# Rounded one-pass products for attention maxima and scores, 32x32 mask tiles and turned mixing products in an eight-core four-layer kernel

## The chip, the cores and the metric

One Trainium2 chip; the program runs on all 8 cores. Each core computes the shared first four batches and four batches of its own, so there is no exchange between cores. The metric is the device time of the slowest core in microseconds, the median over runs.

## The reference

For a batch of 256 tokens of 128 channels, four residual layers follow each other: a convolution with a graph message step and a gated update, a feed-forward step repeated 30 times, a graph attention, and an attention whose four heads hold four query experts each. Only the last is touched by the change, and the degrees and the normalising of the third beside it:

```python
sx = jnp.einsum('bsh,ndh->bnsd', x, hl_w) + hl_b[None, :, None, :]
pad = sx == 0
q = jnp.einsum('bnsd,neod->bneso', sx, wq)
k = jnp.einsum('bnsd,nod->bnso', sx, wk)
v = jnp.einsum('bnsd,nod->bnso', sx, wv)
causal = jnp.where(jnp.tril(jnp.ones((s, s), bool)), 0.0, -jnp.inf).astype(x.dtype)
scores = jnp.einsum('bnesd,bntd->bnest', q, k) * d ** 0.5 + causal
att = jax.nn.softmax(scores, axis=-1)
qkv = jnp.where(pad[:, :, None], 0.0, jnp.einsum('bnest,bntd->bnesd', att, v))
...
mixed = jnp.einsum('bnsed,bnse->bnsd', out.reshape(b, nh, s, ne, d), gs)
hn = layernorm(mixed + resid, ln_g, ln_b)
...
hx = jax.nn.relu(jnp.where(pm, 0.0, fx @ fc1_w.T + fc1_b))
hx = layernorm(jnp.where(pm, 0.0, hx @ fc2_w.T + fc2_b) + fx, fnorm_g, fnorm_b)
```

with s = 256 tokens, d = 32, four heads, four experts. The graph attention before it sums the rows of a masked attention matrix to degrees.

## The kernel before, in words

The first stage (convolution and the 30-step recurrence, lines 60 to 1024) ends near 437 us of the span. The last stage, the function `attentions`, holds both attentions. Each engine runs its own list of steps, written out by hand in an order of calls (`turn_adj(0)`, `turn_x(0)`, ...); semaphores tie the lists together, and some waits are placed in the lists only to keep two steps off one piece of PSUM. So the order on an engine is fixed, and an engine that waits holds up all that stands behind.

For each of eight images the graph attention turns the normalised input (`normalise` on ScalarE, L1767), projects it, forms attention by head (`score`), weighs it with the adjacency (`weigh` on VectorE), sums degrees (`degree_rows`, then `degrees`, L1246, a product with four columns `head_row`) and multiplies (`result`). VectorE and GpSimd normalise the outcome.

For each of the core's four batches b the last attention follows. `keys_values` and `queries` (L1293) multiply into PSUM; ScalarE copies them out as f32 (`keep_kv` L1861, `keep_q` L1868). The queries' PSUM, `p_m`, is also that of the maxima. The softmax needs the largest score of a query over its keys first: `maxima(b, r, pair)` runs six times a batch (three rounds r, two pairs of heads). It multiplies queries by keys, each head on its 32 rows of the array (L1305), and adds the causal mask with a full 128x128 product of an identity and the constant `below` (L1310); VectorE reduces each round to maxima (`top_of`, L2162), which frees `p_m`. Round 0 has products of 128 columns, rounds 1 and 2 of 256. After the sixth round the maxima are split into two bf16 parts and turned (`turn_maxima`).

`scores(b, n)` runs three times a batch, for pairs of key and query halves. It computes the scores again with keys on the partitions: the mask `above` (L1329, rounds 0 and 2), minus the maxima by 16 small products with `pick` (L1335), plus keys times queries, one f32 product a head (L1339):

```python
for h in range(H):
    last = pe.matmul(p_t[:, h, :], kv[rows(h), b % 2, 0, keys], qT[rows(h), b % 2, :, queries],
                     start=False, stop=True, tile_position=(h * HD, 0), skip_group_check=True)
last.then_inc(s["t_psum"], 1)
```

ScalarE takes the exponents (`exponent`, L1885). `values` (L1348) and `weight_sums` (L1358) multiply with the weights, four heads on four column tiles of the array. Gates follow: `gates`, `gate_parts`, `gate_logits`, `gate_weights`, then `widen_gates` (L1390, into half of the scores' PSUM, `p_t`), `weigh_outputs` on VectorE, `mix` (L1399, L1401; the weighed outputs are the stationary operand, the constant `centre`, which subtracts the mean, moves), a norm whose root is GpSimd's (L2520), `turn_fx` (L1408), two layers (L1413, L1419, L1420), `mix_layers` (L1428), a second norm (L2524), `turn_fout` (L1435), `final_gates` (L1441), and the addition to x on VectorE (L2302).

On VectorE, the end of the first stage holds one step for this stage: a bf16 copy of the identity (L606), in the middle of the start of the recurrence.

Of the kernel before, what the change touches and what calls it, by code (L numbers as in the profile page):

```python
# [12 lines left out]
P = 128  # L13
# [110 lines left out]
def build_constants(pool, c, zeroed, masks):  # L124

    for n in ("w_q", "w_kv", "w_gate", "w_fc"):
# [3 lines left out]
    pool.memset(below[:, :], 0.0).then_inc(masks, 1)  # L130
    pool.memset(above[:, :], 0.0).then_inc(masks, 1)
# [9 lines left out]
    pool.affine_select(out=above[:, :], in_=above[:, :], compare_op=ALU.is_ge, fill=MASKED, base=0,  # L141
                       pattern=[[1, P]], channel_multiplier=-1).then_inc(masks, 1)
# [72 lines left out]
def gated_conv(nc, ctx, d, c, sem, p):  # L215
# [4 lines left out]
    if True:  # L220
# [230 lines left out]
        def vector(dve):  # L451
# [157 lines left out]
            return convolved, passed, candidate, close, closed, next_norm, (ones_done, 4)  # L609
# [476 lines left out]
def attentions(nc, ctx, d, c, out):  # L1086
# [38 lines left out]
    qT, kv = sb("qT", [P, 2, E, N]), sb("kv", [P, 2, 2, N])  # L1125
    top, topT = sb("top", [P, J, H, E]), sb("topT", [P, 2, J * P], BF16)
    outT, prodT = sb("outT", [P, 2, J, E, P]), sb("prodT", [P, J, E, P])
# [13 lines left out]
    def ps(n, s):  # L1141
# [11 lines left out]
             "ex_ready exT_psum exT_ready sx_psum sx_ready nonzero_ready kv_psum kv_ready q_psum q_ready max_psum "  # L1153
             "top_ready top2_half top2_ready topT_psum topT_ready t_psum weighed values_psum out_ready sums_psum "
             "gate_psum sums_gate z_psum z_over z_norm z_sum logits g_top g_low g_exp g_sum g_over g_w g_scaled "
             "gateT_psum gateT_ready wide_psum prod_ready u_psum u_bn u_var u_rstd unit_ready fx_psum fx_ready "
# [37 lines left out]
    def tensor(pe):  # L1194
# [102 lines left out]
        def maxima(b, r, pair):  # L1297
            to, start, count = TOP_ROUNDS[r]
            width = P * (to + 1)
            pe.wait_ge(s["kv_ready"], b + 1)  # L1300
            pe.wait_ge(s["q_ready"], b + 1)
            for e in range(count):
                for k in range(2):
                    h = 2 * pair + k
                    pe.matmul(p_m[:, k, e * width:(e + 1) * width],  # L1305
                              qT[rows(h), b % 2, start + e, to * P:(to + 1) * P], kv[rows(h), b % 2, 0, 0:width],
                              start=e == 0, stop=False, tile_position=(h * HD, 0), skip_group_check=True)

            for k in range(2):
# [785 lines left out]
    def vector(dve):  # L2095
# [209 lines left out]

        weigh(0, 0)
        weigh(0, 1)
        weigh(1, 0)
        weigh(1, 1)
        degrees(0)  # L2310
        weigh(2, 0)
# [397 lines left out]
```

## Time and profile before

| | |
|---|---|
| runs | 676.46, 677.43, 677.81 us (median 677.43) |
| profiled execution | 677.29 us |
| its span on the slowest core (core 5) | 675.0 us; the cores from 669.5 to 675.0 us |
| TensorE | busy 616.5 us (91%) |
| VectorE / ScalarE / GpSimd | 459.3 (68%) / 373.8 (55%) / 347.1 (51%) |

Times in the rows are microseconds from the first instruction of core 5, unless marked ns. PE is TensorE's products, PEld its weight loads, DVE VectorE, ACT ScalarE, POOL GpSimd. A plain f32 product stands in the trace as two records, a product of rounded parts or of bf16 as one. Ends of matmuls are modelled, so the distance between starts tells more than a duration. A few matmul records are missing.

### The profile page before, as it was taken

Reading aid. Unit: us, or ns where it says so; the run is one execution under the profiler, and the core shown is the slowest. Engines: PE = TensorE matmul, PEld = TensorE weight load, DVE = VectorE, ACT = ScalarE, POOL = GpSimd, SP = SyncE. Lnnn points to the kernel's source line nnn. Section 1 sums busy time; section 2 is a strip of 40 time slices with the busy share of each in tenths; the row PEclk is TensorE's granted clock in tenths of the full one; section 3 lists DMA queues with packets and bytes.
Section 4 is the critical chain, followed back from the end, with each engine's and each line's share of the span. In section 5 each row is a group of like instructions: output and inputs, shape, how many; then the busy total and the mean of one; then the engine's idle time right before and its main releaser. Section 6 shows DMA issues by size and latency. Waiting matters only on the chain. (4 is left out here: it accounts for less than half of the span.)

```text
span 675.0 us, 13485 instructions; the slowest of 8 cores (669.5 to 675.0 us)
## 1 busy us (share of the span) xinstructions
PE 616.5 (91%) x4634; PEld 447.3 (66%) x4634; DVE 459.3 (68%) x1509; ACT 373.8 (55%) x1019; POOL 347.1 (51%) x607
## 2 busy tenths in 40 slices
PE   2889999999999999999999999779998999989763
PEld 1778888886677777777777777556675466666452
DVE  4544455448799999999999999716866634553422
ACT  1212323334788888888888898368654532422200
POOL 2450211115699999999999999704854200021300
PEclk9989999997999999999999999979999999996965
DMA  7120001000000000000000000012000000000000
GB/s 202 35 54 17 1 1 32 1 1 0 2 1 2 1 1 1 2 1 2 0 1 2 1 1 1 1 48 61 20 1 1 1 2 1 3 2 9 9 8 9
DMA packets 11192, 9.16 MB, mean 14 GB/s; under 512 B 3061, under 2 KB 10614, under 8 KB 11126
## 3 DMA queue, kind: packets, MB, share of 16 engines
q1 hardware_dynamic: 10624, 8.29, 4.3%
q8 instruction: 39, 0.64, 0.4%
q14 instruction: 27, 0.22, 0.1%
q10 hardware_dynamic: 502, 0.02, 0.0%
HBM read 7.77 MB, written 0.52 MB: 12 GB/s over the span
## 5 line engine op out<-in xcount | busy, mean ns | idle before, releaser
L863 POOL TENSOR_TENSOR r_scale<-r_spread,minus_half 128x2 f32<-128x2 f32 x240 | 169.2, 705 | 32.4 <-DVE r_spread L983 20.2
L60 DVE BATCH_NORM_STATS2 r_bn<-r_h 128x6 f32<-128x256 f32 x240 | 103.7, 432 | 9.2 <-ACT r_h L926 3.7
L926 ACT ACTIVATE r_h<-r_h 128x256 f32<-128x256 f32 x240 | 98.4, 410 | 0.0
L869 POOL TENSOR_SCALAR r_h<-r_h,r_scale 128x128 f32<-128x128 f32 x210 | 78.8, 375 | 0.0
L965 DVE TENSOR_SCALAR r_h<-r_h,r_scale 128x128 f32<-128x128 f32 x240 | 73.4, 306 | 1.6 <-POOL r_scale L863 1.6
L906 PE MATMUL c_gate<-ffn_w,r_hT 128*128 128x128 f32 x384 | 68.3, 300 | 0.0
L906 PEld LDWEIGHTS c_gate<-ffn_w,r_hT 128*128 128x128 f32 x384 | 50.0, 190 | 11.5
L983 DVE TENSOR_SCALAR r_spread<-r_bn 128x2 f32<-128x2 f32 x240 | 51.5, 215 | 0.1
L2162 DVE TENSOR_REDUCE t_top<-t_maxima 128x4 f32<-128x1024 f32 (+1 forms) x24 | 29.4, 1225 | 32.1 <-PE t_maxima L1310 32.0
L83 POOL TENSOR_TENSOR rstd<-var,minus_half 128x2 f32<-128x2 f32 x24 | 17.5, 730 | 56.4 <-DVE var L77 56.4
L2520 POOL TENSOR_TENSOR t_u_rstd<-t_u_var,minus_half 128x8 f32<-128x8 f32 x4 | 6.7, 1669 | 69.0 <-DVE t_u_var L2239 69.0
L922 ACT ACTIVATE r_t<-c_gate 128x256 f32<-128x256 f32 x92 | 35.2, 383 | 11.9 <-PE c_gate L906 4.6
L207 PE MATMUL c_conv<-g_h1u,g_w2u 128*128 128x256 f32 x136 | 40.5, 298 | 0.0
L208 PE MATMUL c_conv<-g_h1r,g_w2u 128*128 128x256 f32 x136 | 39.3, 289 | 0.0
L209 PE MATMUL c_conv<-g_h1u,g_w2r 128*128 128x256 f32 x136 | 39.2, 288 | 0.0
L1885 ACT ACTIVATE t_weights<-t_scores 128x1024 f32<-128x1024 f32 x24 | 23.4, 1021 | 28.2 <-PE t_scores L1339 28.2
L978 DVE SCALAR_TENSOR_TENSOR r_h<-r_t,c_gate 128x256 f32<-128x256 f32 x92 | 37.0, 402 | 0.0
L906 PE MATMUL c_conv<-ffn_w,r_hT 128*128 128x128 f32 x192 | 34.7, 304 | 0.0
L2102 DVE TENSOR_TENSOR t_weights<-t_att,t_maxima 128x1024 f32<-128x1024 f32 x16 | 19.2, 1218 | 22.4 <-ACT t_att L1796 20.3
L906 PE MATMUL c_nmp<-ffn_w,r_hT 128*128 128x128 f32 x192 | 34.4, 302 | 0.0
L906 PE MATMUL c_dist<-ffn_w,r_hT 128*128 128x128 f32 x192 | 34.2, 300 | 0.0
L892 PE MATMUL c_h<-ident,r_h 128*128 128x128 f32 x160 | 31.2, 276 | 1.9 <-POOL r_h L869 1.9
(344 smaller groups left out, 1554.4 us busy)
## 6 DMA issues: line engine op xcount, KB each, us to landing
g_adj<-in_adj SPq DMA_DIRECT2D x8, 256.0 KB, 3.3
t_adj<-in_adj SPq DMA_DIRECT2D x8, 256.0 KB, 2.7
x<-in_x SPq DMA_DIRECT2D x8, 128.0 KB, 7.0
g_w<-in_conv SPq DMA_DIRECT2D x1, 576.0 KB, 10.8
g_w<-in_conv SPq DMA_DIRECT2D x1, 512.0 KB, 8.5
out<-x SPq DMA_DIRECT2D x4, 128.0 KB, 1.8
g_w<-in_wih SPq DMA_DIRECT2D x1, 384.0 KB, 11.3
w_late<-in_w_late SPq DMA_DIRECT2D x1, 322.0 KB
```

Of the source, the lines that this page charges most:

```text
L60: return dve.bn_stats(six, two_tiles.rearrange("p t d -> p d t"))
L207: pe.matmul(out, su, mu, start=start, stop=False, skip_group_check=True)
L208: pe.matmul(out, su, mr, start=False, stop=False, skip_group_check=True)
L209: return pe.matmul(out, sr, mu, start=False, stop=stop, skip_group_check=True)
L863: pool.tensor_tensor(scale[:, g, :], spread[:, g, :], c["minus_half"][:, 0:TG], ALU.pow)\
L869: pool.tensor_scalar(h[:, g, a, :], h[:, g, a, :], scale[:, g, a:a + 1], 1.0, ALU.mult, ALU.mult)\
L906: last = pe.matmul(bank[:, a, :], hT[:, g, a, :], w[:, :], start=False, stop=True, skip_group_check=True)
L922: act.activation(t[:, g, :, :], source, ACT.Tanh).then_inc(tanh_done, 1)
L926: act.activation(h[:, g, :, :], h[:, g, :, :], ACT.Silu).then_inc(silu_done, 1)
L965: dve.tensor_scalar(h[:, g, a, :], h[:, g, a, :], scale[:, g, a:a + 1], 1.0, ALU.mult, ALU.mult)\
L978: dve.scalar_tensor_tensor(h[:, g, :, :], t[:, g, :, :], 0.01, source, ALU.mult, ALU.add)\
L983: dve.tensor_scalar(spread[:, g, :], bn6[:, g, 2::3], D * LN_EPS, None, ALU.add)\
```

## The change

Of the last stage, the keys and queries get rounded copies (`ku`, `qu`, F32R, which TensorE multiplies as it does the convolution's operands) and the rests (`kr`, `qr`), which GpSimd subtracts. The maxima use the rounded copies alone. The scores use three products of rounded parts, with the four heads innermost, for one f32 product. The masks are added by 32x32 tiles: `below` and `above` hold 32 rows for each of four column blocks, copied to the other three groups of 32 partitions by VectorE. The mixing products have `centre` as the stationary operand and the data as the moving one, and their results are copied by ScalarE and turned back by TensorE. The gates are widened in four products of 256 columns for eight of 128. The degrees are turned instead of multiplied. The normalising of the graph attention goes from ScalarE to VectorE. And the lists of all five engines in this stage are written out in another order, with other waits.

```diff
-    pool.affine_select(out=below[:, :], in_=below[:, :], compare_op=ALU.is_ge, fill=MASKED, base=0,
-                       pattern=[[-1, P]], channel_multiplier=1).then_inc(masks, 1)
+    pool.affine_select(out=below[0:HD, :, :], in_=below[0:HD, :, :], compare_op=ALU.is_ge, fill=MASKED, base=0,
+                       pattern=[[HD, P // HD], [-1, P]], channel_multiplier=1).then_inc(masks, 1)
...
             dve.wait_ge(masks, MASKS)
+            for name in ("below", "above"):
+                for h in range(1, H):
+                    dve.tensor_copy(c[name][h * HD:(h + 1) * HD, :, :], c[name][0:HD, :, :]).then_inc(ones_done, 1)
             dve.tensor_copy(c["ident16"][:, :], ident[:, :]).then_inc(ones_done, 1)
...
         def degrees(i):
-                last = pe.matmul(f1[:, j * H:(j + 1) * H], degT[:, i % 2, j * P:(j + 1) * P], head_row[:, :],
-                                 start=True, stop=True)
+                last = pe.transpose(f1[:, j * P:(j + 1) * P], degT[:, i % 2, j * P:(j + 1) * P], ident[:, :])
...
         def maxima(b, r, pair):
-            pe.wait_ge(s["kv_ready"], b + 1)
-            pe.wait_ge(s["q_ready"], b + 1)
+            pe.wait_ge(s["ku_ready"], b + 1)
+            pe.wait_ge(s["qu_ready"], b + 1)
...
-                              qT[rows(h), b % 2, start + e, to * P:(to + 1) * P], kv[rows(h), b % 2, 0, 0:width],
+                              qu[rows(h), b % 2, start + e, to * P:(to + 1) * P], ku[rows(h), b % 2, 0:width],
...
-            for k in range(2):
-                last = pe.matmul(p_m[:, k, :].rearrange("p (e c) -> p e c", e=count)[:, :, width - P:width],
-                                 ident16[:, :],
-                                 below[:, :].rearrange("p (o c) -> p o c", o=1).broadcast_to([P, count, P]),
-                                 start=False, stop=True, skip_group_check=True)
+            for i in range(P // HD):
+                for k in range(2):
+                    h = 2 * pair + k
+                    last = pe.matmul(p_m[rows(i), k, :].rearrange("p (e c) -> p e c", e=count)[:, :, width - P:width],
+                                     ident16[rows(h), rows(h)],
+                                     below[rows(h), i:i + 1, :].broadcast_to([HD, count, P]),
+                                     start=False, stop=True, tile_position=(h * HD, i * HD), skip_group_check=True)
...
         def scores(b, n):
             pe.wait_ge(s["topT_ready"], b + 1)
+            pe.wait_ge(s["rest_ready"], b * 2 + 2)
             if frm == to:
-                for h in range(H):
-                    pe.matmul(p_t[:, h, :].rearrange("p (e c) -> p e c", e=E), ident16[:, :],
-                              above[:, :].rearrange("p (o c) -> p o c", o=1).broadcast_to([P, E, P]),
-                              start=True, stop=False, skip_group_check=True)
+                for i in range(P // HD):
+                    for h in range(H):
+                        pe.matmul(p_t[rows(i), h, :].rearrange("p (e c) -> p e c", e=E), ident16[rows(h), rows(h)],
+                                  above[rows(h), i:i + 1, :].broadcast_to([HD, E, P]), start=True, stop=False,
+                                  tile_position=(h * HD, i * HD), skip_group_check=True)
...
-            for h in range(H):
-                last = pe.matmul(p_t[:, h, :], kv[rows(h), b % 2, 0, keys], qT[rows(h), b % 2, :, queries],
-                                 start=False, stop=True, tile_position=(h * HD, 0), skip_group_check=True)
+            for k, (key, query) in enumerate(((ku, qu), (kr, qu), (ku, qr))):
+                for h in range(H):
+                    last = pe.matmul(p_t[:, h, :], key[rows(h), b % 2, keys], query[rows(h), b % 2, :, queries],
+                                     start=False, stop=k == 2, tile_position=(h * HD, 0), skip_group_check=True)
...
         def widen_gates(b):
-            for j in range(J):
-                for e in range(E):
-                    last = pe.matmul(p_t[:, 2 + j, e * P:(e + 1) * P], to_head[:, e, :], gateT[:, j * P:(j + 1) * P],
-                                     start=True, stop=True)
+            for e in range(E):
+                last = pe.matmul(p_t[:, 2 + e // 2, (e % 2) * N:(e % 2 + 1) * N], to_head[:, e, :], gateT[:, :],
+                                 start=True, stop=True)
...
         def mix(b):
+            for e in range(E):
+                pe.matmul(f0, centre[:, :], prodT[:, e, :, :], start=e == 0, stop=False, skip_group_check=True)
+            pe.matmul(f0, centre[:, :], resid[:, :], start=False, stop=True, skip_group_check=True)\
+              .then_inc(s["mix_psum"], 1)
+
+        def turn_mix(b):
+            pe.wait_ge(s["mixT_ready"], b + 1)
             for j in range(J):
-                for e in range(E):
-                    pe.matmul(f0[:, j * P:(j + 1) * P], prodT[:, j, e, :], centre[:, :], start=e == 0, stop=False,
-                              skip_group_check=True)
-                last = pe.matmul(f0[:, j * P:(j + 1) * P], resid[:, j * P:(j + 1) * P], centre[:, :], start=False,
-                                 stop=True, skip_group_check=True)
+                last = pe.transpose(f1[:, j * P:(j + 1) * P], mixT[:, j * P:(j + 1) * P], ident[:, :])
             last.then_inc(s["u_psum"], 1)
...
         def mix_layers(b):
             pe.wait_ge(s["fc2_ready"], b + 1)
+            pe.matmul(f1, centre[:, :], fxT[:, :], start=True, stop=False, skip_group_check=True)
+            pe.matmul(f1, centre[:, :], fc2m[:, :], start=False, stop=True, skip_group_check=True)\
+              .then_inc(s["mix2_psum"], 1)
+
+        def turn_layers(b):
+            pe.wait_ge(s["mix2T_ready"], b + 1)
...
         def keep_kv(b):
+            act.activation(ku[:, b % 2, :], a0, ACT.Copy).then_inc(s["ku_ready"], 1)
...
+        def round_q(b):
+            act.wait_ge(s["q_psum"], b + 1)
+            after(act, s["rest_ready"], (b - 1) * 2)
+            after(act, s["t_psum"], (b - 1) * 3)
+            after(act, s["max_psum"], (b - 1) * 6)
+            act.activation(qu[:, b % 2, :, :].rearrange("p e n -> p (e n)"), p_m[:, :, :].rearrange("p a n -> p (a n)"),
+                           ACT.Copy).then_inc(s["qu_ready"], 1)
...
+        def keep_mix(b):
+            act.wait_ge(s["mix_psum"], b + 1)
+            after(act, s["u_psum"], b)
+            act.activation(mixT[:, :], f0, ACT.Copy).then_inc(s["mixT_ready"], 1)
...
+        def rest(b):
+            pool.wait_ge(s["kv_ready"], b + 1)
+            after(pool, s["t_psum"], (b - 1) * 3)
+            pool.tensor_tensor(kr[:, b % 2, :], kv[:, b % 2, 0, :], ku[:, b % 2, :].bitcast(F32), ALU.subtract)\
+                .then_inc(s["rest_ready"], 1)
+            pool.wait_ge(s["q_ready"], b + 1)
+            pool.tensor_tensor(qr[:, b % 2, :, :], qT[:, b % 2, :, :], qu[:, b % 2, :, :].bitcast(F32), ALU.subtract)\
+                .then_inc(s["rest_ready"], 1)
```

In the lists themselves a call or a wait changes its place. Two places matter below. The first is TensorE in the middle of batch 1 of the maxima, from the masked scores (0,2) on; `w_q` marks the queries of batch 2, `t_kv,t_qT` (later `t_ku,t_qu`) into `t_maxima` a round of maxima. Before:

```order
L1329 MATMUL t_scores<-above,ident 128x512 x4
L1335 MATMUL t_scores<-t_topT,pick 128x128 x16
L1339 MATMUL t_scores<-t_qT,t_kv 128x512 x4
L1305 MATMUL t_maxima<-t_kv,t_qT 128x256 x4
L1310 MATMUL t_maxima<-below,ident 128x2x128 x2
L1263 MATMUL t_turned<-ident,t_heads_xn 128x128 x2
L1348 MATMUL t_values<-t_weights,t_kv 32x512 x8
L1319 MATMUL t_turned<-ident,top 128x128 x2
L1293 MATMUL t_maxima<-t_sxT,w_q 128x256 x4
```

Now:

```order
L1338 MATMUL t_scores<-above,ident 32x512 x16
L1344 MATMUL t_scores<-t_topT,pick 128x128 x16
L1349 MATMUL t_scores<-t_qu,t_ku 128x512 x4
L1349 MATMUL t_scores<-t_qu,t_kr 128x512 x4
L1349 MATMUL t_scores<-t_qr,t_ku 128x512 x4
L1298 MATMUL t_maxima<-t_sxT,w_q 128x256 x4
L1274 MATMUL t_turned<-t_heads_xT,w_late 32x256
L1358 MATMUL t_values<-t_weights,t_kv 32x512 x8
L1310 MATMUL t_maxima<-t_ku,t_qu 128x256 x4
L1317 MATMUL t_maxima<-below,ident 32x2x128 x8
```

The queries of the next batch moved from behind the batch's last round of maxima to ahead of its last two rounds, with a head product and the values of batch 0 between them and the round that follows.

The second place is TensorE near the end, from the scores (3,1) to the masked scores (3,2), the last ones. `t_gateT,to_head` is the widening of the gates, `t_fx`, `t_fc1n`, `t_fc2m` are the layers of earlier batches. Before:

```order
L1335 MATMUL t_scores<-t_topT,pick 128x128 x16
L1339 MATMUL t_scores<-t_qT,t_kv 128x512 x4
L1419 MATMUL t_turned<-ones,bias 128x128
L1420 MATMUL t_turned<-t_fc1n,w_fc 128x128
...
L1428 MATMUL t_turned<-centre,t_fxT 128x128
L1428 MATMUL t_turned<-centre,t_fc2m 128x128
...
L1408 MATMUL t_turned<-ident,t_unit 128x128 x2
L1329 MATMUL t_scores<-above,ident 128x512 x4
```

Now:

```order
L1344 MATMUL t_scores<-t_topT,pick 128x128 x16
L1349 MATMUL t_scores<-t_qu,t_ku 128x512 x4
L1349 MATMUL t_scores<-t_qu,t_kr 128x512 x4
L1349 MATMUL t_scores<-t_qr,t_ku 128x512 x4
L1414 MATMUL t_turned<-ident,t_mixT 128x128 x2
L1399 MATMUL t_scores<-t_gateT,to_head 128x256 x4
L1420 MATMUL t_turned<-ident,t_unit 128x128 x2
L1450 MATMUL t_turned<-ident,t_unit 128x128 x2
L1338 MATMUL t_scores<-above,ident 32x512 x16
```

The second layer and the second mixing of batch 1 moved from between these scores to behind them; the widening of batch 2, which stood ahead of the scores (3,1), moved in between.

## Rows read from the trace of the kernel before

**Rows 1.** Windows view: busy us and (instructions) by engine, then granted clock, DMA.

```profile
core 5: us, PE busy (x) PEld busy (x) DVE busy (x) ACT busy (x) POOL busy (x), PEclk, DMA share, GB/s
150.00:437.00 287.00, 282.54 (x1755) 202.08 (x1753) 273.34 (x1021) 239.25 (x754) 251.18 (x462) 0.99 0.01 1
438.50:497.00 58.50, 53.79 (x529) 36.03 (x531) 31.85 (x65) 41.14 (x78) 26.52 (x35) 0.94 0.12 37
497.00:603.60 106.60, 101.04 (x1159) 64.28 (x1158) 58.18 (x128) 39.80 (x68) 20.19 (x25) 1.00 0.01 2
...
626.60:675.00 48.40, 26.94 (x214) 20.65 (x214) 16.02 (x60) 6.83 (x14) 8.31 (x8) 0.67 0.03 9
```

**Rows 2.** Waits of PE, 497 to 603.6 us: total, times, longest.

```profile
PE t_maxima L1305 <- DVE t_top L2162: 1.5, 3, 0.8
```

**Rows 3.** Timeline, one batch's rounds: start, us, engine, line, operation, count [idle before <- releaser].

```profile
553.52 1.13 PE L1305 MATMUL t_maxima<-t_kv,t_qT 32*128 32x256 f32 x8
...
554.59 0.39 PE L1310 MATMUL t_maxima<-below,ident 128*128 128x256 bf16 x2
...
554.82 1.03 PE L1329 MATMUL t_scores<-above,ident 128*128 128x512 bf16 x4
555.02 1.22 DVE L2162 TENSOR_REDUCE t_top<-t_maxima 128x4 f32<-128x1024 f32 x1 [0.89 <-PE t_maxima L1310]
...
555.78 0.40 PE L1335 MATMUL t_scores<-t_topT,pick 32*128 32x128 bf16 x16
...
556.01 1.08 PE L1339 MATMUL t_scores<-t_qT,t_kv 32*128 32x512 f32 x8
...
556.93 1.02 PE L1305 MATMUL t_maxima<-t_kv,t_qT 32*128 32x256 f32 x8
...
557.88 0.39 PE L1310 MATMUL t_maxima<-below,ident 128*128 128x256 bf16 x2
...
558.20 0.62 PE L1269 MATMUL t_turned<-t_heads_xT,w_late 128*32 128x256 f32 x2
```

**Rows 4.** Timeline, a round of 128-column products, and the values behind it.

```profile
547.08 1.16 PE L1305 MATMUL t_maxima<-t_kv,t_qT 32*128 32x128 f32 x16
...
548.18 0.60 PE L1310 MATMUL t_maxima<-below,ident 128*128 128x512 bf16 x2
...
548.71 1.07 PE L1348 MATMUL t_values<-t_weights,t_kv 128*32 128x512 f32 x8
```

**Rows 5.** Timeline, products of rounded parts in the convolution stage.

```profile
140.96 0.27 PE L208 MATMUL c_gate<-g_w1r,g_xTu 128*128 128x128 f32 x1
...
141.07 0.28 PE L209 MATMUL c_gate<-g_w1u,g_xTr 128*128 128x128 f32 x1
...
146.05 0.28 PE L208 MATMUL c_conv<-g_h1r,g_w2u 128*128 128x256 f32 x1
...
146.16 0.28 PE L209 MATMUL c_conv<-g_h1u,g_w2r 128*128 128x256 f32 x1
```

**Rows 6.** Lines, 497 to 603.6 us: names, shapes, count | busy us, mean ns | idle.

```profile
L1868 ACT ACTIVATE t_qT<-t_maxima 128x1024 f32<-128x1024 f32 x3 | 3.1, 1024 | 3.5 <-PE t_maxima L1293 3.5
L2511 POOL TENSOR_TENSOR t_yg<-t_yn,wide 128x256 f32<-128x256 f32 x4 | 2.9, 725 | 5.3 <-DVE t_yn L2130 5.3
...
L1846 ACT ACTIVATE t_exT<-t_turned 128x256 f32<-128x256 f32 x3 | 1.1, 382 | 3.2 <-PE t_turned L1275 3.2
```

**Rows 7.** Timeline, VectorE's one copy for the last stage.

```profile
148.32 0.22 DVE L606 CAST ident<-ident 128x128 bf16<-128x128 f32 x1
```

**Rows 8.** Timeline, last batch: its first and last scores, a widening, the last addition.

```profile
603.64 1.03 PE L1329 MATMUL t_scores<-above,ident 128*128 128x512 bf16 x4
...
625.47 1.08 PE L1339 MATMUL t_scores<-t_qT,t_kv 32*128 32x512 f32 x8
...
642.76 3.78 PE L1390 MATMUL t_scores<-t_gateT,to_head 16*128 16x128 f32 x16 [0.46 <-ACT t_gateT L1904]
...
670.82 0.42 DVE L2302 TENSOR_TENSOR x<-x,t_gated 128x256 f32<-128x256 f32 x1
```

More of the change, by code:

```diff
@@ L129, in build_constants @@
     pool.memset(head_row[:, :], 0.0).then_inc(masks, 1)
-    pool.memset(below[:, :], 0.0).then_inc(masks, 1)
-    pool.memset(above[:, :], 0.0).then_inc(masks, 1)
+    pool.memset(below[:, :, :], 0.0).then_inc(masks, 1)
+    pool.memset(above[:, :, :], 0.0).then_inc(masks, 1)
     pool.memset(c["top2"][:, :, :, :], 0.0).then_inc(masks, 1)
@@ L1535, in tensor @@
-        degrees(5)
-        turn_ex(0)
         pe.wait_ge(s["att_ready"], 14)
         score(7)
+        pe.wait_ge(s["yT_ready"], 4)
+        keys_values(0)
+        pe.wait_ge(s["ah_ready"], 14)
+        queries(0)
+        pe.wait_ge(s["kv_ready"], 1)
+        turn_result(3)
+        result(4)
+        degrees(5)
+        degree_rows(6)
+        pe.wait_ge(s["q_ready"], 1)
+        maxima(0, 0, 0)
         pe.wait_ge(s["y_ready"], 4)
-        result(4)
+        turn_result(4)
+        pe.wait_ge(s["degT_ready"], 7)
@@ L1629, in tensor @@
         pe.wait_ge(s["top_ready"], 12)
-        queries(2)
-        pe.wait_ge(s["out_ready"], 2)
-        keys_values(2)
+        maxima(2, 0, 0)
         scores(1, 0)
-        maxima(2, 0, 0)
-        gates(0)
-        weight_sums(0)
+        turn_sums_gates(0)
         pe.wait_ge(s["top_ready"], 13)
         maxima(2, 0, 1)
-        pe.wait_ge(s["sums_gate"], 1)
-        values(1, 0)
+        turn_heads(7)
+        multiply_heads(6)
+        pe.wait_ge(s["weighed"], 8)
         scores(1, 1)
@@ L1700, in tensor @@
         maxima(3, 2, 1)
+        pe.wait_ge(s["mix2T_ready"], 1)
+        turn_gate_weights(1)
+        gates(2)
         widen_gates(1)
-        gates(2)
+        turn_maxima(3)
         weight_sums(2)
-        pe.wait_ge(s["unit2_ready"], 1)
-        turn_maxima(3)
+        pe.wait_ge(s["topT_ready"], 4)
+        turn_layers(0)
+        pe.wait_ge(s["prod_ready"], 4)
+        scores(3, 0)
         turn_sums_gates(2)
-        pe.wait_ge(s["topT_ready"], 4)
-        turn_fout(0)
-        mix(1)
@@ L1721, in tensor @@
-        pe.wait_ge(s["f_low"], 1)
-        first_layer(1)
-        pe.wait_ge(s["fc1_ready"], 2)
-        mix(2)
-        scores(3, 1)
-        pe.wait_ge(s["u_var"], 3)
+        turn_fout(0)
+        pe.wait_ge(s["prod_ready"], 6)
+        scores(3, 2)
+        pe.wait_ge(s["fo_ready"], 1)
+        first_layer(1)
+        mix(2)
+        pe.wait_ge(s["out_ready"], 7)
+        values(3, 1)
+        pe.wait_ge(s["fc1_ready"], 2)
+        turn_mix(2)
+        final_gates(0)
+        gates(3)
+        weight_sums(3)
@@ L1761, in scalar @@
     def scalar(act):
-        def normalise(i):
-            after(act, s["xT_psum"], i - 1)
-            for j in range(J):
-                t = batch(i) * J + j
-                last = act.activation(xn[:, i % 2, j, :], x[:, t, :], ACT.Identity, bias=c["shift"][:, t:t + 1],
-                                      scale=c["rstd"][:, t:t + 1])
-            last.then_inc(s["xn_ready"], 1)
         def keep_xT(i):
@@ L2095, in vector, with normalise @@
     def vector(dve):
+        def normalise(i):
+            after(dve, s["xT_psum"], i - 1)
+            for j in range(J):
+                t = batch(i) * J + j
+                last = dve.tensor_scalar(xn[:, i % 2, j, :], x[:, t, :], c["rstd"][:, t:t + 1],
+                                         c["shift"][:, t:t + 1], ALU.mult, ALU.add)
+            last.then_inc(s["xn_ready"], 1)
         def weigh(i, pair):
```

761 lines of the change are left out of this document (392 added, 369 removed).

## The prediction

> **What bounds the kernel now.** I first cut the span into stretches by the windows view [rows 1]. From 150 to 437 us the feed-forward recurrence runs, and VectorE is busy 273.3 of 287 us: whatever is added to VectorE there lengthens the kernel. From 438.5 us on the last stage runs, the one the change rewrites. Up to 603.6 us it is TensorE's: busy 101.0 of 106.6 us in the stretch from 497 us, at a granted clock of 1.00, the 2.4 GHz level, while VectorE has 58.2, ScalarE 39.8 and GpSimd 20.2 us of work. The list of waits says the same: TensorE's longest wait in that stretch, for the reduction of the maxima, sums to 1.5 us [rows 2]. So a microsecond of TensorE work saved here is nearly a microsecond of time. After 603.6 us this ends: TensorE is busy 26.9 of the last 48.4 us, at a clock of 0.67, and one dependency chain per batch decides.
>
> In the timeline of one round [rows 3] the reader is to see how long each kind of product holds TensorE: the distance from its start to the start of the next kind. A record is not a product: a plain f32 product shows as two, so four products of 128x256 are eight records.
>
> **The parts, one by one.**
>
> *Maxima in one pass.* 128 products a core, in 24 rounds. Now a round with two heads of 256 columns holds TensorE from 553.52 to 554.59 and from 556.93 to 557.88 us, 1.01 us on average [rows 3]; a round of 128-column products 1.10 us, 547.08 to 548.18 [rows 4]. Rounded operands already run in the convolution: 256 columns start every 0.11 to 0.12 us, I take 0.117, and last 0.28; 128 columns every 0.11 [rows 5]. They take one pass there; that they do so in row tiles of 32 no row shows. Two heads run beside each other, so a wide round is two products in sequence, 0.23, and 0.16 until the last has ended: 0.40 us, 0.61 less, 16 times, -9.8 us. A narrow round is four in sequence, 4 x 0.11 + 0.16 = 0.60, 0.50 less, 8 times, -4.0. Bounds: -13.8 and, if each still takes four passes, 0.
>
> *Masks as 32x32 tiles.* In the scores, four masks of 512 columns hold TensorE 0.96 us (554.82 to 555.78), 4 x 0.23 [rows 3]. Sixteen tiles, all on different rows or columns of the array, could run at once. No row shows 16; rows show four column tiles at once (eight records of 512 columns, four f32 products, 1.07 us [rows 4], which one after another would be 4 x 4 x 0.23) and four row tiles: 16 picks hold TensorE 0.23 us, 0.015 a start [rows 3]. So 16 x 0.015 + 0.23 = 0.47, 0.47 less, 6 rounds in the stretch, -2.8 us; the bound on the other side is a rival below. In the maxima, two masks become eight: narrow rounds 0.53 [rows 4], of which 0.1 is the change of shape below, to 0.35, 8 x -0.1 = -0.8; wide rounds 0.23 to 0.24, nothing.
> By the Trainium skill, "TensorE: Matmul & The Clock Gate", section "Wait — 56ns, not 53.3ns?", starts of matmuls are never closer than about 25 ns. The picks' 0.015 us disagrees with that, at least for row tiles; by the page, as an estimate, each masked round would save 0.16 us less, some 1 us in all.
>
> *Scores as three rounded products.* One group of four f32 products holds TensorE 0.92 us (556.01 to 556.93) [rows 3]; three one-pass groups, heads innermost so that the four row groups run side by side, are 3 x 0.23 + 0.16 = 0.86. Nine rounds in the stretch: -0.5 us. The picks ahead of them stay.
>
> *More changes of tile shape.* Counted in the order of the last stage, TensorE goes from one tile shape to another 122 times before and 146 times after. A mask followed by the same shape gives way after 0.23 us (554.59 to 554.82), one followed by another shape after 0.32 (557.88 to 558.20) [rows 3]: 0.09 us a change, 24 x 0.09 = +2.2, of which 2.0 in the stretch.
> The Trainium skill, "TensorEngine Tiling (Array Packing)", section "Key Properties", says that a change of tiling mode drains the engine. If a drain cost all that a one-pass product lasts beyond its turn, 0.16 us, this would be, as an estimate, +3.8 instead of +2.2.
>
> *Turned mixing.* Five products of 256 columns with a fixed stationary instead of ten of 128, two instead of four in the second mixing: 7 x 4 x 0.117 = 3.3 us against 28 records x 0.11 = 3.1, and four transposes more, 4 x 0.11. +0.6 a batch, two batches in the stretch, +1.2. On the chain of one batch come two copies by ScalarE (0.38 each [rows 6]) and two pairs of transposes, 2 x (0.38 + 0.38), about 1.5 us, 2 at half clock. Widening the gates: 4 x 0.47 against 16 x 0.117, nothing.
>
> *Degrees* as transposes: two records less, eight times, 16 x 0.11 = -1.8 us.
>
> *Order.* The queries of the next batch now stand between rounds of maxima instead of behind the last. Of the 5.6 us that TensorE is idle in the stretch I give back 2.
>
> *Work put elsewhere.* Four rounded copies of the queries (1.02 us each [rows 6]) and of the keys on ScalarE: 5.6 us more beside 39.8 of 106.6. The rests on GpSimd: 0.73 us for 256 columns [rows 6], so 3.6 us a batch, 14.5 in all beside 20.2 of 106.6; in its queue they stand ahead of the degree roots of image 6 and of the norm of image 4, and would hold those back if the queries came late. The normalising goes from ScalarE (41.1 of 58.5 us busy) to VectorE (31.9 of 58.5). All three I cost at nothing while TensorE is the bound; without that cover they would cost 2 x 1.02 us a batch at the queries. On VectorE, at 148.3 us, six copies of masks come ahead of one cast of 0.22 us [rows 7]. Six casts like it are 1.3 us; at the reduction's pace (1024 columns in 1.22 us [rows 3]) they are 3.7. The waits around them cover some: +1, from 0 to 3.7.
>
> *The end.* From the first scores of the last batch (603.64) to the end of its last, (625.47 + 1.08), lie 22.9 us [rows 8], with TensorE's half-clock work of the batches before in between. The new order has there 1.2 + 0.9 us of scores, four activations of 1024 columns, 1.02 each [rows 6], mixing, one widening and its two products on VectorE: I get 15 us, -8. Behind it the chain to the last addition (670.82) has 44.7 us; it gains the 2 us above, and what was moved behind it from batches 1 and 2 must find room in the gaps of TensorE at the 1.2 GHz level (widening took 3.78 us there): +3. Net -3 us, from -8 to +3.
>
> **Sum.** 497 to 603.6 us: -9.8 - 4.0 - 2.8 - 0.8 - 0.5 + 2.0 + 1.2 - 2.0 = -16.7. Degrees -1.8, end -3, copies +1: **-20.5**. The profiled run took 677.29 us, the median of the three shown 677.43: 657.
>
> **Rivals.**
> *The gain is half eaten.* With shorter products the loop round, reduction, round (0.40 + 0.24 + 1.22 + gaps, about 2.1 us, six a batch) and the two reads of the queries stand bare more often. For it: one buffer for maxima and queries. Against: 6 x 2.1 and the two reads, 2 x 2.04, are 17 us a batch, where TensorE's stretch less the savings, 90 us for four batches, leaves it 22. Half of the stretch's gain and none at the end: -8.4 - 1.8 + 1, some 668.
> *More at the end.* The end keeps a full clock and gives its whole 8 us, the order 4: 650.
> *Slower: four passes in row tiles.* If rounded operands in 32-row tiles are paid like f32, the maxima save nothing and the three score groups take 3 x 0.92 = 2.76 instead of 0.92, 12 x 1.84 = +22. With masks -4, shapes +2.2, degrees -1.8, copies +1, end -3 that is +16: 694. Between this and the forecast the time crosses today's where somewhat less than half of the one-pass gain is there. Against it: plain f32 products in row tiles do keep the pace of four passes side by side, so the tile by itself adds none.
> *Slower: tiles one after another.* If the masks' tiles queue for the array, 16 x 0.23 instead of 0.96, +2.7, 8 times, and 1.4 and 0.7 us more in the maxima's rounds: +44 on masks that were to give 4, so 704 at the most, and slower than now once about half of the tiles queue.
> For it: no row has 16 tiles. By the Trainium skill, "TensorE: Matmul & The Clock Gate", section "Part 3: Packing small matmuls — row/col tiling", 16 such tiles ran 10.6 times as fast as one by one; no row of this trace shows it.
> *No change.* Savings and new waits cancel: 677.
>
> **Chances.** Forecast 0.56, half eaten 0.22, more at the end 0.13, four passes 0.04, queued tiles 0.03, no change 0.02. Range: from 643, the second gain rival with shape changes and copies at nothing, to 671, the half-eaten case with copies and shapes at their upper bounds. A difference of 0.2% is about what a measurement of this kernel can tell from no change; by the cases faster by more has 0.91, within 0.02, slower by more 0.07.
>
> **What would show it.** In the profile after: a wide round of maxima under 0.5 us between its first product and its masks; sixteen mask tiles in about 0.5 us; three score groups in about 0.85 us; TensorE still busy over nine tenths from the first maxima to the last batch's first scores, a stretch some 17 us shorter; 15 us from there to its last scores. I am wrong if the rounds are short but TensorE waits for the reductions or for the second read of the queries, if TensorE's products per column cost as before, or if the end, at half clock, grows by what the middle saves.

## The result and the profile after

| | us |
|---|---|
| changed kernel | 670.25 median (669.89 to 671.08, 4 runs) |
| kernel before, on the same chip | 677.28 median (676.46 to 677.81, 4 runs) |
| ratio | 0.9899, 95% interval 0.9882 to 0.9916 |
| profiled execution of the changed kernel | 671.08, span 669.0 on core 3 |

The kernel became 1.0% faster: 7.0 us, where 20 were forecast. The direction and the range held, the size did not. In some executions the cores of one die show a lower granted clock and take some per cent longer; the ratios leave these out. Where the time stands, by the starts of the same steps in the two timelines, on the slowest core of each (core 5 before, core 3 after):

| from | to | before | after | |
|---|---|---|---|---|
| start | last product of the recurrence | 432.7 | 433.2 | +0.5 |
| that | first scores of the first batch | 85.9 | 86.4 | +0.5 |
| that | first scores of the last batch | 85.0 | 73.8 | -11.3 |
| that | last masked scores of the last batch | 20.6 | 14.5 | -6.1 |
| that | end of the span | 50.7 | 61.1 | +10.4 |

Forecast were -18.5 us for the second and third line together; they gave -10.8. The last two were to give -3 and gave +4.3. So the forecast missed in two places. Windows of the changed kernel, columns as in [rows 1]:

```profile
core 3: us, PE busy (x) PEld busy (x) DVE busy (x) ACT busy (x) POOL busy (x), PEclk, DMA share, GB/s
150.00:436.00 286.00, 281.18 (x1753) 202.63 (x1752) 273.54 (x1025) 239.47 (x754) 250.11 (x461) 0.99 0.00 1
493.00:593.40 100.40, 94.24 (x1282) 57.44 (x1281) 65.94 (x125) 45.27 (x79) 34.48 (x37) 0.86 0.01 2
514.00:534.00 20.00, 17.29 (x204) 9.82 (x205) 13.93 (x28) 9.48 (x16) 7.25 (x12) 0.57 0.01 2
554.00:561.00 7.00, 6.96 (x54) 3.85 (x46) 2.87 (x7) 4.12 (x5) 0.00 (x0) 1.00 0.00 1
559.00:567.00 8.00, 8.00 (x41) 5.99 (x34) 6.02 (x7) 0.87 (x2) 2.92 (x2) 0.63 0.00 1
...
626.00:669.00 43.00, 22.14 (x60) 14.49 (x60) 12.83 (x52) 4.47 (x12) 9.46 (x8) 0.54 0.03 10
```

TensorE is still busy over nine tenths of the stretch, 94.2 of 100.4 us, but no longer at 1.00: the granted clock is 0.86 there, where [rows 1] has 1.00. It falls to the 1.2 GHz level for most of 514 to 534 us, and again at 561 us, where TensorE does not pause: 6.96 of 7 us busy ahead of the fall, 8.00 of 8 around it. What a round costs at either level, in the timeline of TensorE:

```profile
519.62 1.02 PE L1338 MATMUL t_scores<-above,ident 32*32 32x512 bf16 x16
520.57 0.61 PE L1344 MATMUL t_scores<-t_topT,pick 32*128 32x128 bf16 x16
520.93 0.78 PE L1349 MATMUL t_scores<-t_qu,t_ku 32*128 32x512 f32 x4
521.51 0.64 PE L1349 MATMUL t_scores<-t_qu,t_kr 32*128 32x512 f32 x4
521.93 0.64 PE L1349 MATMUL t_scores<-t_qr,t_ku 32*128 32x512 f32 x4
522.37 0.95 PE L1310 MATMUL t_maxima<-t_ku,t_qu 32*128 32x128 f32 x8
...
552.34 0.50 PE L1310 MATMUL t_maxima<-t_ku,t_qu 32*128 32x256 f32 x4
552.77 0.30 PE L1317 MATMUL t_maxima<-below,ident 32*32 32x256 bf16 x8
552.82 0.47 PE L1338 MATMUL t_scores<-above,ident 32*32 32x512 bf16 x16
553.22 0.40 PE L1344 MATMUL t_scores<-t_topT,pick 32*128 32x128 bf16 x16
553.42 0.49 PE L1349 MATMUL t_scores<-t_qu,t_ku 32*128 32x512 f32 x4
553.74 0.40 PE L1349 MATMUL t_scores<-t_qu,t_kr 32*128 32x512 f32 x4
553.97 0.41 PE L1349 MATMUL t_scores<-t_qr,t_ku 32*128 32x512 f32 x4
```

Read start to start at the high level: a wide round of maxima 0.43 us (552.34 to 552.77), where it was 1.01 [rows 3]; sixteen mask tiles 0.40 (to 553.22), where four masks took 0.96; three score groups 0.77, in the round before this one (549.58 to 550.35). The products cost about what the forecast gave them (0.40, 0.47, 0.86). At the low level the same masks take 0.95 (519.62 to 520.57) and the three score groups 1.44 (520.93 to 522.37), so in those 17 us the new masks are as dear as the old ones were at the high level, and the scores dearer (0.92 [rows 3]).

By the Trainium skill, "TensorE: Matmul & The Clock Gate", section "Part 3: Packing small matmuls — row/col tiling", 16 tiles at once ran 10.6 times as fast as one by one; the trace agrees roughly, 16 x 0.23 against 0.40 is 9.2. The same page of the Trainium skill, section "Wait — 56ns, not 53.3ns?", puts starts at least about 25 ns apart. For products in row tiles the trace does not agree: 16 picks take 0.20 us (553.22 to 553.42), 13 ns each.

Waits of TensorE, 493 to 593.4 us: total, times, longest. They stand in the first batch's rounds, ahead of 519 us. In all TensorE is idle 6.2 us of the stretch (100.40 less 94.24), hardly more than the 5.6 before [rows 1]:

```profile
PE t_maxima L1310 <- DVE t_top L2225: 2.7, 3, 1.7
PE t_turned L1326 <- DVE top L2237: 1.4, 2, 1.2
PE t_maxima L1310 <- DVE t_weights L2164: 1.1, 1, 1.1
```

The second place is the end. The timeline of TensorE from the last widening on:

```profile
626.23 3.78 PE L1399 MATMUL t_scores<-t_gateT,to_head 16*128 16x256 f32 x8 [0.46 <-ACT t_gateT L1935]
631.71 3.78 PE L1407 MATMUL t_turned<-t_prodT,centre 128*128 128x256 f32 x8 [1.71 <-DVE t_unit L2340]
...
637.47 0.44 PE L1414 MATMUL t_turned<-ident,t_mixT 128*128 128x128 f32 x2 [0.93 <-ACT t_foT L1966]
...
643.66 0.63 PE L1420 MATMUL t_turned<-ident,t_unit 128*128 128x128 f32 x2
...
645.71 1.06 PE L1425 MATMUL t_turned<-t_fxT,w_fc 128*128 128x256 f32 x2
649.95 0.66 PE L1450 MATMUL t_turned<-ident,t_unit 128*128 128x128 f32 x2 [3.18 <-DVE t_unit L2340]
...
650.87 1.22 PE L1432 MATMUL t_turned<-t_fc1n,w_fc 128*128 128x256 f32 x2
653.20 1.22 PE L1437 MATMUL t_turned<-t_fxT,centre 128*128 128x256 f32 x2 [1.11 <-ACT t_foT L1966]
...
656.80 0.69 PE L1444 MATMUL t_turned<-ident,t_mix2T 128*128 128x128 f32 x2 [0.87 <-DVE t_f_low L2348]
660.59 0.69 PE L1450 MATMUL t_turned<-ident,t_unit 128*128 128x128 f32 x2 [3.10 <-DVE t_unit L2340]
```

From the last widening to the span's end are 42.8 us, before 32.2 (642.76 to 675.0, [rows 8]). From 637.47 on the releasers in brackets belong to batches 1 and 2, the last one excepted: batch 3's turning of the mixing (637.47) stands behind the copy that frees f1 of batch 1 (`t_foT`), its second layer (650.87) behind batch 2's outputs, which TensorE awaits for 3.18 us, its second mixing (653.20) behind batch 2's `t_foT`, its turned layers (656.80) behind batch 2's logits (`t_f_low`).

### The profile page after: what moved, and what is told of

It is laid out like the page before. It is cut to its first block and busy times, and to the rows that moved or that the text cites. A ratio compares the mean times of both kernels' runs of the same rounds, so it can differ in the third digit from the quotient of the medians.

```text
span 669.0 us, 13654 instructions; the slowest of 8 cores (662.6 to 669.0 us)
## 1 busy us (share of the span) xinstructions
PE 607.8 (91%) x4694; PEld 436.5 (65%) x4694; DVE 472.0 (71%) x1531; ACT 375.3 (56%) x1019; POOL 360.6 (54%) x615
## 5 line engine op out<-in xcount | busy, mean ns | idle before, releaser
L895 PE MATMUL c_xT<-ident,r_h 128*128 128x128 f32 x160 | 31.1, 276 | 1.1 <-POOL r_h L872 1.1
L939 ACT ACTIVATE r_hT<-c_xT 128x256 f32<-128x256 f32 x80 | 30.3, 379 | 2.4 <-PE c_xT L895 2.3
```

The source lines that it names most:

```text
L895: last = pe.transpose(p_hT(m)[:, a, :], h[:, g, a, :], ident[:, :])
```

## Experiments

Two theories for the stretch: the clock (A), or the loop of rounds and reductions (B). For the end: the half banks and the order that they force (C), against turning and half clock by themselves. Times are medians; ratios are to the kernel before in the same session, with 95% intervals. Differences in us between kernels are of medians, some from different sessions; by the ratios some come out otherwise: the filling 7.7 us for 6.7, the masks 2.6 for 3.45, the end 9.7 for 8.7. The kernels named with fill (but for fill_tile), f32_scores_again, unturned_warm and unturned_widen hold the filling of fill_mid.

**Filling the waits.** `hold` puts dense products in front of five waits of the first batch; nobody reads them:

```diff
+        def hold(n, to):
+            for k in range(n):
+                pe.matmul(to[:, k % 2, :], ident16[:, :], below[:, :, :].rearrange("p i c -> p (i c)"), start=True,
+                          stop=True, skip_group_check=True)
...
+        hold(6, p_t)
         pe.wait_ge(s["top_ready"], 5)
         maxima(0, 2, 1)
```

> The changed kernel with 17 dense products that nobody reads (rounded 128x128 by 512 columns into the banks of the scores, which are free then) put in front of five waits of TensorE in the first batch's maxima: 4 before the second round, 1 before the next queries, 2 and 6 before rounds five and six, 4 before the turning of the maxima; 17 x 0.23 = 3.9 us, where TensorE was idle about 5 us. Theory A (clock): the idle time lets the granted clock fall to 0.5 from 516 to 534 us, and the products there take twice as long; with it held the clock is 1.00 up to 550 us, the last batch's first scores come 7 to 9 us earlier and the time is about 662. Theory B (loop): the time went into the waits for the reductions themselves and TensorE at half clock only fills them; then the clock rises but the time stays at 669 to 672.

Measured: 663.56 us, 0.9785 (0.9771 to 0.9800); 6.7 us less for 3.9 us of added work. The control puts the same products on one tile (`to[rows(0), ...]`, `ident16[rows(0), rows(0)]`):

> The control to fill_mid: the same 17 products of 512 columns at the same places, each on one 32x32 tile of the array instead of on all of it. They hold TensorE as long and move everything behind them in the same way. If fill_mid won its 6.7 us because the order or the waits were shifted, this wins as much: 663 to 664. If it won them by the granted clock alone, then the time goes with the clock that the rows of this run show between 500 and 535 us: near 664 where it is 1.00 there, near 670 where it falls to 0.5 as without them.

Measured: 668.91 us, 0.9859 (0.9837 to 0.9881). Windows of fill_mid and then of fill_tile, core 5 (the columns of the windows above):

```profile
508.00:514.00 6.00, 5.51 (x54) 2.74 (x48) 5.67 (x6) 2.84 (x8) 5.89 (x7) 1.00 0.00 0
514.00:520.00 6.00, 5.51 (x98) 3.20 (x96) 5.38 (x14) 3.50 (x6) 2.17 (x4) 1.00 0.01 3
520.00:526.00 6.00, 5.16 (x113) 2.90 (x108) 5.66 (x10) 4.72 (x8) 2.89 (x4) 1.00 0.01 3
```

```profile
508.00:514.00 6.00, 5.69 (x56) 2.65 (x55) 5.90 (x7) 2.35 (x7) 5.46 (x6) 1.00 0.00 0
514.00:520.00 6.00, 6.00 (x70) 3.09 (x70) 4.31 (x11) 2.90 (x5) 2.10 (x3) 0.57 0.01 3
520.00:526.00 6.00, 5.88 (x70) 3.88 (x64) 3.73 (x10) 4.21 (x7) 2.88 (x4) 0.50 0.01 3
```

Same places, same lengths, and the clock parts them. In fill_tile it fell on all eight cores, on three of them only for 3 to 4 us ahead of the first scores, on five until 527 to 533 us: from the first batch's first scores to the second's these five took 24.7 to 26.2 us, the other three 20.8, as all eight cores of fill_mid did (after: 24.1 to 27.2; before: 21.6). So it was the clock (A); the waits as such were not the loss.

**The maxima alone, and without.** The one-pass maxima in the kernel before, all else and the order unchanged:

```diff
+            act.activation(qu[:, b % 2, :, :].rearrange("p e n -> p (e n)"), p_m[:, :, :].rearrange("p a n -> p (a n)"),
+                           ACT.Copy).then_inc(s["qu_ready"], 1)
...
-                              qT[rows(h), b % 2, start + e, to * P:(to + 1) * P], kv[rows(h), b % 2, 0, 0:width],
+                              qu[rows(h), b % 2, start + e, to * P:(to + 1) * P], ku[rows(h), b % 2, 0:width],
```

> The kernel before with one part of the change alone: maxima from rounded copies of queries and keys (the copies by ScalarE, 1.02 and 0.38 us a batch more), order and everything else as before. My prediction's terms: -13.8 us for the 24 rounds and up to +4 us for the second reading of the queries, 667 to 668, if TensorE is the bound in this order too. Theory A (clock): in the old order too the shorter rounds leave waits, the granted clock falls in the stretch, and less than half of the gain remains: 671 to 676. Theory B (loop): clock 1.00, gain of 5 to 9 us.

Measured: 669.05 us, 0.9878 (0.9853 to 0.9903): 9.0 us, as much as the whole change gave. What is missing of the 13.8 is about accounted for on core 4, 497 to 596 us: TensorE is idle 7.3 us there (99.00 less 91.73), before 5.6 [rows 1], and the clock is 0.97, worth up to 3 us (0.03 x 99, an estimate). The two waits of the rounds themselves, for the reductions and for the second reading of the queries, before 1.5 [rows 2] and 0.6:

```profile
PE t_maxima L1308 <- DVE t_top L2170: 2.0, 4, 0.8
PE t_maxima L1308 <- ACT t_qT L1876: 1.7, 2, 0.9
```

The reverse, the changed kernel with f32 maxima (`qT`, `kv` for `qu`, `ku`):

> The changed kernel with the maxima as plain f32 products again (from the unrounded queries and keys), all else as changed. Theory A (clock): the rounds are 0.5 to 0.6 us longer, 13.8 us in all, but TensorE waits less, the granted clock stays at 1.00 through the stretch, and some 10 us come back: 670 to 676. Theory B (loop): no clock to win back; the six rounds of the first batch hide in waits, the other eighteen cost 0.5 to 0.6 us each, +10: 680 or more. If the maxima were never worth anything, 670.

Measured: 688.71 us, 1.0167 (1.0143 to 1.0191): in the range of theory B (680 or more), but not by its mechanism, which had a clock of 1.00. I had expected longer rounds to keep the clock up; windows of core 0 and of core 5 say otherwise:

```profile
500.00:550.00 50.00, 47.51 (x671) 29.59 (x667) 34.65 (x66) 27.94 (x49) 20.80 (x25) 0.97 0.01 2
```

```profile
500.00:550.00 50.00, 47.53 (x403) 27.63 (x401) 26.17 (x51) 18.98 (x32) 19.81 (x26) 0.63 0.01 1
```

Equally busy, 671 instructions against 403: one program, two clocks, and spans of 672.2 and 689.1 us. So short maxima are not what lets the clock fall this far: they are long here, and in the old order short ones left it at 0.97. It comes with the rest of the change, the new order and the mask tiles among it, which before_round does not have. With the waits filled:

> The kernel of fill_mid with the maxima as plain f32 products again. Run f32_maxima mixed two things: rounds that are longer and a granted clock that fell on some cores. Where the clock held there, the four batches took 12.1 us more than in fill_mid (28.47, 23.32, 25.23 and 26.44 against 24.76, 20.83, 22.33 and 23.42 from mark to mark). If the one-pass maxima are worth that, this kernel takes 674 to 677. If the clock still falls, 680 or more; if waits hide the longer rounds, under 670.

Measured: 676.12 us, 0.9974 (0.9963 to 0.9985), 12.6 us over fill_mid. That is what the one-pass maxima are worth with the waits filled.

**The other products**, each undone in fill_mid. Masks as whole products (`ident16[:, :]` and a 128x128 constant, as in the diff's removed lines):

> The kernel of fill_mid with the masks as whole 128x128 products again, as before the change (eight copies by VectorE at 148 us in place of six). By the rows of the changed kernel a masked round of scores takes 0.40 to 0.52 us with tiles and 0.96 without: six such rounds in the stretch, +0.45 to +0.55 each, narrow rounds of maxima 0.34 against 0.43, wide ones the same: +3 to +4 us, 667. If the drains between tile shapes eat that, 663 to 664.

Measured: 667.01 us, 0.9824 (0.9797 to 0.9852): 3.45 us, as expected, though the interval just meets that of fill_mid. The clock differs too. Windows of core 5, fill_mid and then full_masks_fill:

```profile
540.00:590.00 50.00, 47.91 (x713) 29.75 (x714) 29.13 (x65) 22.43 (x33) 6.29 (x4) 0.93 0.01 2
```

```profile
540.00:590.00 50.00, 47.67 (x607) 29.15 (x599) 29.03 (x62) 21.79 (x33) 6.30 (x4) 1.00 0.01 2
```

In this window the clock is under 1.00 on six of the eight cores of fill_mid (0.93 to 0.97) and on one of full_masks_fill (0.97); on all eight of the changed kernel, on two of the kernel before, on five of before_round and on three of f32_maxima_fill. So this later fall does not come by the order alone: the mask tiles have a part in it, and the short maxima too, as far as one execution of each kernel tells. Where the clock stays at 1.00, the way from the first batch's first scores to the last batch's is 66.6 us in fill_mid (cores 1 and 4) and 70.6 with whole masks: there the tiles are worth 4.0 us.

Scores as one f32 product and no rests (`kv[rows(h), b % 2, 0, keys], qT[rows(h), b % 2, :, queries]`); the four runs of the first try, median 672.41, lay too far apart for an interval, so it ran twice:

> The kernel of fill_mid with the weights' scores as one plain f32 product a head again (no rests on GpSimd). The three rounded groups take 0.77 us (549.58 to 550.35 in the changed kernel), the plain one 0.92 [rows 3]: nine rounds in the stretch, +1.4 us, some 665. If the wait for the rests cost anything, less: 662 to 663.

> The kernel of f32_scores_fill once more, as its four runs lay between 662 and 683 us. Three rounded groups against one plain one: 0.15 us a round by the rows, nine rounds in the stretch: +1.4 us against fill_mid, 665. If the wait for the rests or the fall of the clock cost what the rounding wins, 662 to 664.

Measured: 663.72 us, 0.9781 (0.9765 to 0.9798), against 663.56: the rounding of the scores is worth nothing measurable. From the first maxima to the first scores this kernel takes 24.1 us and fill_mid 24.8, so of the 0.15 us a round that the rounded parts win, 1.4 in all, half is given back there; by which wait was not followed.

**The end.** First own banks with a new order, then the banks alone:

```diff
+    def of_mix(b):
+        return p_m[:, 0, 0:N] if b else f1
...
-        turn_fout(2)
         second_layer(3)
-        pe.wait_ge(s["fo_ready"], 3)
+        pe.wait_ge(s["f_low"], 2)
+        turn_fout(2)
         mix_layers(3)
```

> The kernel of fill_mid with another end: the turned mixings, the second layer, the last outputs and the final gates of batches 1 to 3 go to banks of their own (those of the maxima and scores, free by then) in place of the two half banks they share, and in the queues of TensorE, ScalarE and VectorE the steps of batch 2 stand beside those of batch 3 so that none waits for a half bank. Same products. Theory C (shared half banks and the order they force): from the third widening to the end the changed kernel takes 42.8 us where before took 32.2; 7 to 10 us of it come back: 654 to 657. Rival (turning and the half clock themselves): the two copies and two turnings and products at 1.2 GHz are what is longer; then 1 to 3 us: 661 to 663.

> The kernel of fill_mid with the banks of free_end_fill and the queues as in the changed kernel, its waits included. If it is the shared half banks as such, most of the 8.7 us that free_end_fill won come back: 655 to 657. If it is the order of the queues, which the half banks only forced, almost nothing: 663 to 664.

Measured: 654.81 us, 0.9642 (0.9614 to 0.9670), with both, 8.7 us under fill_mid; with the banks alone 663.24 to 700.57 us, median 672.67, ratio 0.9796 (0.9773 to 0.9818), as fill_mid. So it is the order, and theory C holds in its second half; the new order on the shared half banks was not run. Part of the gain is the clock's: behind the last widening it is 0.65 where fill_mid has 0.54, and TensorE is busy 19.6 us for 22.2. The last chain of free_end_fill in TensorE's timeline, core 7:

```profile
618.16 3.78 PE L1414 MATMUL t_scores<-t_gateT,to_head 16*128 16x256 f32 x8 [0.46 <-ACT t_gateT L1953]
...
623.32 3.78 PE L1422 MATMUL t_turned<-t_prodT,centre 128*128 128x256 f32 x8
...
628.42 0.44 PE L1429 MATMUL t_maxima<-ident,t_mixT 128*128 128x128 f32 x2
...
631.97 0.44 PE L1435 MATMUL t_turned<-ident,t_unit 128*128 128x128 f32 x2 [1.26 <-DVE t_unit L2327]
633.06 0.70 PE L1440 MATMUL t_turned<-t_fxT,w_fc 128*128 128x256 f32 x2 [0.66 <-ACT t_fxT L1971]
...
635.00 1.07 PE L1447 MATMUL t_scores<-t_fc1n,w_fc 128*128 128x256 f32 x2
...
636.58 1.22 PE L1452 MATMUL t_turned<-t_fxT,centre 128*128 128x256 f32 x2
...
639.12 0.44 PE L1459 MATMUL t_maxima<-ident,t_mix2T 128*128 128x128 f32 x2 [0.48 <-ACT t_mix2T L1965]
...
643.38 0.66 PE L1465 MATMUL t_scores<-ident,t_unit 128*128 128x128 f32 x2 [3.47 <-DVE t_unit L2353]
```

First layer to second 1.94 us here, 5.16 in the changed kernel (645.71 to 650.87); the waits in these lines are batch 3's own. Then the mixing of batches 1 to 3 without turning:

```diff
-            pe.matmul(f1, centre[:, :], fxT[:, :], start=True, stop=False, skip_group_check=True)
+                for j in range(J):
+                    for k, source in enumerate((fxT, fc2m)):
+                        last = pe.matmul(of_layers(b)[:, j * P:(j + 1) * P], source[:, j * P:(j + 1) * P], centre[:, :],
+                                         start=k == 0, stop=k == 1, skip_group_check=True)
```

> The kernel of free_end_fill with the mixings of batches 1 to 3 as before the change (products with the centring matrix moving, ten of 128 columns and four), so without the copy by ScalarE and the two transposes, twice a batch. Theory C: turning costs the chain 0.38 + 0.63 + gaps, about 1.0 us at half clock, twice, for the last batch: 2 us under free_end_fill. If turning is what made the end long, 5 to 8 us under it. If other work hides it, the same within 0.7.

Measured: 651.77 us, 0.9602 (0.9575 to 0.9629): turning costs 3.0 us here.

**Holding the clock elsewhere.** `hold` in front of the waits of the end, in the changed kernel and in unturned_fill, and ahead of the first widening:

> The changed kernel with 61 dense products that nobody reads (into the two banks of the maxima, free at the end) in front of the waits of TensorE from the third widening on, sized to about nine tenths of each wait. Theory A (clock): some 16 us of products on the chain behind the last scores run at 0.5; with the clock held they take half, -6 to -8 us, about 663. Rival: the end hangs on VectorE, GpSimd and the order of TensorE's queue, and the products put in hold up what stands behind them: 669 to 673.

> The kernel of unturned_fill with 37 dense products that nobody reads in front of TensorE's waits behind the third widening, into banks that are free there. Theory A (clock): the fourth widening, the last mixing and the layers behind it run at 0.5 to 0.9 for about 11 us of products; with the clock held 3 to 5 us of it come back: 647 to 649. Rival: the products stand in the way of the chain as much as they win, as in warm_end, which gained 2.5 of 7: 650 to 652.

> The kernel of unturned_fill with three dense products that nobody reads ahead of the first widening of the gates, where TensorE has no wait and where the granted clock falls in the changed kernel (560 us) and on some cores of unturned_fill. They cost 3 x 0.23 = 0.7 us. If they keep the clock, 3 us of half clock (6 us at 0.5) come back on those cores: 649 to 650. If not, 652 to 653.

Measured: warm_end 667.73 us, 0.9843 (0.9827 to 0.9860), 2.5 us by the medians and 3.8 by the ratios, where 6 to 8 were expected. The products put in stand in part in the chain's way: on core 7 the last mixing (630.22) and batch 2's turned outputs (649.34) start right behind them, with no wait between. unturned_warm 648.75 us, 0.9559 (0.9534 to 0.9584), 3.0 us: on its slowest core the clock behind 620 us is 0.78, in unturned_fill 0.61. unturned_widen 653.25, 0.9629 (0.9605 to 0.9652): no gain. From 540 to 590 us the clock is 0.97 to 1.00 on its cores, in unturned_fill 0.93 to 1.00, so three products ahead of the widening shorten the falls there but don't pay. unturned_warm is the fastest version, 4.4% under the kernel before.

## Why the prediction was right in its sign and wrong in its size

- **Maxima, -13.8 us**: nearly right with the waits filled, 12.6. In the old order 9.0: the waits and second reads that I costed at nothing took back 1.7 us of idle time, and the clock of 0.97 up to 3.
- **Masks, -3.6**: right in size by the median, 3.45, by luck in part: the 3.45 are net of their copies and of the shape changes, forecast apart at up to +2.2, and of a clock that is lower with the tiles. At 1.00 they are worth 4.0.
- **Scores, -0.5**: nothing, 0.2 within the noise.
- **Degrees, -1.8**: from start to start the four records took 0.36 us (485.37 to 485.73 before) and the two take 0.22 (506.88 to 507.10 after), so nearer to -1.1; no run takes them apart.
- **The stretch**: this step failed. "Up to 603.6 us it is TensorE's ... at a granted clock of 1.00" is true of the kernel before, and I carried the 1.00 over to another order and smaller products without asking whether it stays. With the waits filled, the way from the recurrence's end to the last batch's first scores is 153.1 us (433.22 to 586.35 on the slowest core of fill_mid) against 170.9 before: -17.8, where the terms gave -18.5. So the terms were about right together, and the clock took 6.7 us of them. How well they fit is in part luck: ahead of the first round of maxima the way is 4.3 us shorter, where -1.8 was forecast, and behind it 13.5, where -16.7 was; and on the two cores of fill_mid where the clock holds from 540 to 590 us it is 149.5 us in all, -21.4. Shape changes (+2.0), mixing in the stretch (+1.2) and the idle time given back (-2) are only in that sum; no run takes them apart.
- **The half-eaten rival** (668) gives nearly the time, by another mechanism: bare waits were to eat the gain, but TensorE's idle time grew from 5.6 to 6.2 us only, and filling the waits with useless work won more than they last.
- **The end, -3**: the second step that failed. From the first to the last scores of the last batch I forecast -8 and -5.8 came (593.37 to 610.48). Behind them +5 was forecast and +10.1 came: I let batches 1 and 2 look for room in TensorE's gaps, while in a fixed queue they do not fill gaps but stand ahead of batch 3 and wait there. By that order 8.7 us were lost, by turning 3.0 for three batches; I had 1.5 to 2 for the last alone.
- **Copies, +1**: VectorE's copies take 2.3 us at 148 us, and the recurrence ends 0.5 us later on the slowest core, 1.3 by the median of the cores, which differ by 4. Tiles one after another, and four passes in row tiles, did not come about.

Open stays what lets the clock fall at 514 to 534 us, as no run has the new order with whole masks and without the filling, and why the cores part by it.

## What to carry to other kernels

Work out a saving on TensorE at both clock levels, and ask of a new order, and of smaller products, whether the level of the old one stays: here half of the missing gain went that way, and 17 products without use brought it back. In a queue with a fixed order, look for the last batch's steps that stand behind an earlier batch's waits; the price of a step moved is the wait that it brings along, not its length. Try the parts alone: one of them, in the old order, gave as much as all together.

## What the runs showed of the hardware that was not expected

The granted clock fell to the 1.2 GHz level while TensorE had no pause to speak of: at 561 us of the changed kernel, with 6.96 of 7 us busy ahead of it and 8.00 of 8 at 559 to 567 us, and at 515 us of fill_tile, with 5.69 of 6 us busy ahead of it and 6.00 of 6 at 514 to 520 us. What it did ahead of them uses a part of the array: products with 16 rows (the widening, from 559.11 us on), and the filling on one 32x32 tile. Whether that is the cause no run shows by itself. By the Trainium skill, "TensorE: Matmul & The Clock Gate", section "HAM oscillation — how this bites in real kernels", it is long waits for data between groups of products that send it down; the fall near 517 us of the changed kernel stands behind a wait of 1.7 us and so agrees in part, the two here do not. Cores with the same program part by it: 672.2 to 689.1 us in f32_maxima.
